# Expert stages: the second product as two short-form products per tile

## The edit

The second product is split as the first one is. The activated chunk goes to a buffer `tmp`; ScalarE copies it, rounded, to `hh`, and VectorE subtracts to get `hl`. GpSimd copies the second weights, rounded, into the left 192 columns of `w2s`, and VectorE puts the low rest into the right 192. TensorE then does two short products per chunk and tile: `hh` by all 384 columns, and `hl` by the left 192. VectorE adds the two halves of the result in PSUM as it takes them out, tile by tile. The result banks and the banks of the first product are 3 each instead of 4 half banks and 4 banks; the raw second weights have 2 buffers instead of 3.

```diff
--- before.py
+++ after.py
@@ -2955,11 +2955,13 @@
         eid = st.sb("eid", [1, NG], I32)
         w1 = st.sb("w1", [P, 2, KC, F])
         w1h, w1l = (st.sb(n, [P, 2, KC, F], F32R) for n in ("w1h", "w1l"))
-        w2 = st.sb("w2", [P, NX, C, D])
+        w2 = st.sb("w2", [P, 2, C, D])
         b1, b2 = st.sb("b1", [P, NX, C]), st.sb("b2", [P, NX, D])
         x = st.sb("x", [P, NX, TG, 2 * P])
         xh, xl = st.sb("xh", [P, 2, KC, N], F32R), st.sb("xl", [P, 2, N], F32R)
-        hT = st.sb("hT", [P, 2, C, N])
+        tmp = st.sb("tmp", [P, 3, N])
+        hh, hl = (st.sb(n, [P, 2, C, N], F32R) for n in ("hh", "hl"))
+        w2s = st.sb("w2s", [P, 2, C, 2 * D], F32R)
         o = st.sb("o", [P, 2, TG, D])
         ident = st.sb("ident", [P, P])
         if add:
@@ -2967,13 +2969,13 @@
             res = st.sb("res", [P, 2, TG, D])
             prob = st.sb("prob", [P, NG])
         ps_t = st.ps("ps_t", [P, KC, S])
-        ps_h = st.ps("ps_h", [P, 4, S])
-        ps_y = st.ps("ps_y", [P, 4, 256])
-        s_x, s_w2, s_b = ([st.sem(f"{n}{u}") for u in range(NX)] for n in ("x", "w2", "b"))
-        s_w1, s_out, s_res = ([st.sem(f"{n}{u}") for u in range(2)] for n in ("w1", "out", "res"))
-        names = "e pr zero xd wh wl wm t xh xs h hc y o pool dve ident".split()
-        (s_e, s_pr, s_zero, s_xd, s_wh, s_wl, s_wm, s_t, s_xh, s_xs, s_h, s_hc, s_y, s_o, s_pool, s_dve,
-         s_ident) = (st.sem(n) for n in names)
+        ps_h = st.ps("ps_h", [P, 3, S])
+        ps_y = st.ps("ps_y", [P, 3, S])
+        s_x, s_b = ([st.sem(f"{n}{u}") for u in range(NX)] for n in ("x", "b"))
+        s_w1, s_w2, s_out, s_res = ([st.sem(f"{n}{u}") for u in range(2)] for n in ("w1", "w2", "out", "res"))
+        names = "e pr zero xd wh wl wm t xh xs h hc hh hl vh vl yt yr o pool dve ident".split()
+        (s_e, s_pr, s_zero, s_xd, s_wh, s_wl, s_wm, s_t, s_xh, s_xs, s_h, s_hc, s_hh, s_hl, s_vh, s_vl, s_yt, s_yr, s_o,
+         s_pool, s_dve, s_ident) = (st.sem(n) for n in names)
         xi = xs_d.rearrange("(g t p) d -> g p t d", t=TG, p=P)
         yo = ys_d.rearrange("(g t p) d -> g p t d", t=TG, p=P)
         hi = add and h_in.rearrange("(g t p) d -> g p t d", t=TG, p=P)
@@ -2999,10 +3001,10 @@
                     sp.dma_start(w1[:, u, 0], w1_d[e][0:P]).then_inc(s_w1[u], 16)
                     sp.dma_start(w1[0:HALF, u, 1], w1_d[e][P:D]).then_inc(s_w1[u], 16)
                     sp.dma_start(w1[HALF:P, u, 1], w1_d[e][P:D]).then_inc(s_w1[u], 16)
+                    if g >= 2:
+                        sp.wait_ge(s_vl, g - 1)
+                    sp.dma_start(w2[:, u], w2_d[e]).then_inc(s_w2[u], 16)
                     u = g % NX
-                    if g >= NX:
-                        sp.wait_ge(s_y, g - NX + 1)
-                    sp.dma_start(w2[:, u], w2_d[e]).then_inc(s_w2[u], 16)
                     if biased:
                         if g >= NX:
                             sp.wait_ge(s_o, g - NX + 1)
@@ -3048,6 +3050,10 @@
                     c.link(pool.tensor_copy(w1h[:, u], w1[:, u]))
                     pool.sem_inc(s_wh, 1)
                     pool.tensor_tensor(w1l[:, u, 0], w1[:, u, 0], w1h[:, u, 0].bitcast(F32), ALU.subtract).then_inc(s_wl, 1)
+                    pool.wait_ge(s_w2[u], (g // 2 + 1) * 16)
+                    if g >= 2:
+                        pool.wait_ge(s_yt, (g - 1) * TG)
+                    pool.tensor_copy(w2s[:, u, :, 0:D], w2[:, u]).then_inc(s_vh, 1)
 
             @block.tensor
             def _(pe):
@@ -3072,9 +3078,9 @@
                     pe.wait_ge(s_wl, g + 1)
                     pe.wait_ge(s_wm, g + 1)
                     for c in range(C):
-                        if g * C + c >= 4:
-                            pe.wait_ge(s_hc, g * C + c - 3)
-                        out, cols = ps_h[:, (g * C + c) % 4, 0:N], slice(c * P, (c + 1) * P)
+                        if g * C + c >= 3:
+                            pe.wait_ge(s_hc, g * C + c - 2)
+                        out, cols = ps_h[:, (g * C + c) % 3, 0:N], slice(c * P, (c + 1) * P)
                         pe.matmul(out, w1h[:, u, 0, cols], xh[:, u, 0], start=True, stop=False)
                         pe.matmul(out, w1h[:, u, 0, cols], xl[:, u], start=False, stop=False)
                         pe.matmul(out, w1l[:, u, 0, cols], xh[:, u, 0], start=False, stop=False)
@@ -3083,15 +3089,18 @@
 
                 def second_product(g):
 
-                    pe.wait_ge(s_w2[g % NX], (g // NX + 1) * 16)
-                    pe.wait_ge(s_hc, (g + 1) * C)
-                    if g >= 1:
-                        pe.wait_ge(s_o, g)
+                    pe.wait_ge(s_vl, g + 1)
+                    pe.wait_ge(s_hl, (g + 1) * C)
                     for t in range(TG):
+                        n, tok = g * TG + t, slice(t * P, (t + 1) * P)
+                        if n >= 3:
+                            pe.wait_ge(s_yr, n - 2)
                         for c in range(C):
-                            m = pe.matmul(ps_y[:, t, 0:D], hT[:, g % 2, c, t * P:(t + 1) * P], w2[:, g % NX, c, :],
-                                          start=(c == 0), stop=(c == C - 1))
-                    m.then_inc(s_y, 1)
+                            pe.matmul(ps_y[:, n % 3, 0:2 * D], hh[:, g % 2, c, tok], w2s[:, g % 2, c, :],
+                                      start=(c == 0), stop=False)
+                            m = pe.matmul(ps_y[:, n % 3, 0:D], hl[:, g % 2, c, tok], w2s[:, g % 2, c, 0:D],
+                                          start=False, stop=(c == C - 1))
+                        m.then_inc(s_yt, 1)
 
                 pe.wait_ge(s_ident, 1)
                 pe.wait_ge(s_zero, 1)
@@ -3118,11 +3127,18 @@
                     if biased:
                         act.wait_ge(s_b[u], (g // NX + 1) * 32)
                     if g >= 2:
-                        act.wait_ge(s_y, g - 1)
-                    for c in range(C):
-                        act.wait_ge(s_h, g * C + c + 1)
-                        act.activation(hT[:, g % 2, c], ps_h[:, (g * C + c) % 4, 0:N], func,
-                                       bias=b1[:, u, c:c + 1] if biased else 0.0).then_inc(s_hc, 1)
+                        act.wait_ge(s_yt, (g - 1) * TG)
+                    for c in range(C + 1):
+                        n = g * C + c
+                        if c < C:
+                            act.wait_ge(s_h, n + 1)
+                            if n >= 3:
+                                act.wait_ge(s_hl, n - 2)
+                            act.activation(tmp[:, n % 3], ps_h[:, n % 3, 0:N], func,
+                                           bias=b1[:, u, c:c + 1] if biased else 0.0).then_inc(s_hc, 1)
+                        if c >= 1:
+                            act.wait_ge(s_hc, n)
+                            act.activation(hh[:, g % 2, c - 1], tmp[:, (n - 1) % 3], ACT.Copy).then_inc(s_hh, 1)
 
                 def store(g):
                     act.wait_ge(s_o, g + 1)
@@ -3159,29 +3175,50 @@
                     dve.tensor_tensor(w1l[0:HALF, u, 1], w1[0:HALF, u, 1], w1h[0:HALF, u, 1].bitcast(F32),
                                       ALU.subtract).then_inc(s_wm, 1)
 
+                def low_w2(g):
+                    u = g % 2
+                    dve.wait_ge(s_vh, g + 1)
+                    dve.tensor_tensor(w2s[:, u, :, D:2 * D], w2[:, u], w2s[:, u, :, 0:D].bitcast(F32),
+                                      ALU.subtract).then_inc(s_vl, 1)
+
+                def low_h(g):
+                    for c in range(C):
+                        n = g * C + c
+                        dve.wait_ge(s_hh, n + 1)
+                        dve.tensor_tensor(hl[:, g % 2, c], tmp[:, n % 3], hh[:, g % 2, c].bitcast(F32),
+                                          ALU.subtract).then_inc(s_hl, 1)
+
                 def put_out(g):
                     u = g % 2
-                    dve.wait_ge(s_y, g + 1)
                     if g >= 2:
                         dve.wait_ge(s_out[u], g // 2 * 16)
-                    full, y = [P, TG, D], ps_y[:, 0:TG, 0:D]
-                    if not biased:
-                        dve.tensor_copy(o[:, u], y).then_inc(s_o, 1)
-                        return
-                    row = bcast(b2[:, g % NX:g % NX + 1, :], full)
-                    if not add:
-                        dve.tensor_tensor(o[:, u], y, row, ALU.add).then_inc(s_o, 1)
-                        return
-                    if g == 0:
+                    if add and g == 0:
                         dve.wait_ge(s_pr, 16)
-                    c.link(dve.tensor_tensor(o[:, u], y, row, ALU.add))
-                    dve.wait_ge(s_res[u], (g // 2 + 1) * 16)
-                    dve.scalar_tensor_tensor(o[:, u], o[:, u], prob[:, g:g + 1], res[:, u], ALU.mult, ALU.add).then_inc(s_o, 1)
+                    if add:
+                        dve.wait_ge(s_res[u], (g // 2 + 1) * 16)
+                    for t in range(TG):
+                        n, to = g * TG + t, o[:, u, t]
```

(16 more changed lines are left out.)

## The computation

```python
# layer 2, three experts, one expert per run of 32 tokens
h = jax.nn.gelu(jnp.einsum('bth,ehf->betf', x, W1) + b1[None, :, None, :], approximate=False)
y = jnp.einsum('betf,efh->beth', h, W2) + b2[None, :, None, :]
# layer 3, attention block, eight experts
h = jax.nn.gelu(xt @ W1[e] + b1[e], approximate=False)
y = h @ W2[e] + b2[e]
# layer 3, feed-forward block, sixteen experts
h = jax.nn.relu(jnp.einsum('becd,edf->becf', expert_in, wi))
expert_out = jnp.einsum('becf,efd->becd', h, wo)
```

## The kernel as it stood

| | before |
|---|---|
| time, median of 3 runs | 4144.36 us |
| lowest, highest | 4141.81, 4167.02 us |
| the profiled execution, its own time | 4161.54 us |
| its span | 4159.8 us |
| PE busy | 3322.1 us (80%) |
| DVE busy | 2426.6 us (58%) |
| ACT busy | 1785.3 us (43%) |
| POOL busy | 1938.5 us (47%) |
| PE busy in 188 us of l3m (3517 to 3705) | 182.80 us |
| DVE, ACT, POOL busy there | 52.57, 75.46, 91.97 us |
| PE busy in 238 us of l4m (3870 to 4108) | 235.04 us |
| DVE, ACT, POOL busy there | 47.11, 65.02, 46.59 us |

### One profiled run, no edit

How to read it: one execution, slowest core, us unless ns; L and a number is a source line. 1 busy time by engine, 2 the same in 40 slices (tenths; PEclk the granted TensorE clock), 3 DMA queues, 4 the chain that set the end, 5 groups by cost and what they waited for, 6 DMA issues and landing times. The chain is left out here.

```text
span 4159.8 us, 54589 instructions
## 1 busy us (share of the span) xinstructions
PE 3322.1 (80%) x18066; PEld 2476.8 (60%) x18066; DVE 2426.6 (58%) x5494; ACT 1785.3 (43%) x3665; POOL 1938.5 (47%) x2767
## 2 busy tenths in 40 slices
PE   4530699999986689969996999999959565976994
PEld 3420455555545578858885555555548565975894
DVE  5779468888887845344443666666742484235221
ACT  2689258888888622202221333333303221431321
POOL 5547257777775444211221555555522254555223
PEclk7555799999998878769998999999969766985997
DMA  4210211111103110022201000000025103841443
GB/s 103 53 39 12 75 24 24 24 24 24 24 22 105 43 39 20 8 80 89 64 24 40 6 14 14 14 18 14 9 76 166 58 24 102 242 128 63 147 137 87
DMA packets 293141, 237.13 MB, mean 57 GB/s; under 512 B 134390, under 2 KB 256010, under 8 KB 292298
## 3 DMA queue, kind: packets, MB, share of 16 engines
q1 hardware_dynamic: 242448, 182.51, 16.1%
q10 hardware_dynamic: 39664, 29.10, 2.3%
q0 software_dynamic: 10752, 22.03, 1.9%
HBM read 156.82 MB, written 76.33 MB: 56 GB/s over the span
## 5 line engine op out<-in xcount | busy, mean ns | idle before, releaser
L732 ACT ACTIVATE l0a_junk<-l0a_ax,l0a_mid 128x768 bf16<-128x768 f32 x448 | 414.7, 927 | 107.7 <-POOL l0a_mid L392 90.3
L1391 ACT ACTIVATE l2a_prob<-l2a_ps_s 128x512 f32<-128x512 f32 x384 | 208.7, 595 | 413.4 <-PE l2a_ps_s L1280 413.4
L883 DVE TENSOR_SCALAR_CACHE_REDUCE l0a_junk<-l0a_ax,l0a_mid 128x768 bf16<-128x768 f32 x320 | 312.8, 1007 | 31.5 <-POOL l0a_mid L392 23.7
L1172 POOL TENSOR_TENSOR l2a_total<-l2a_total,l2a_prob 128x512 f32<-128x512 f32 x192 | 240.7, 1278 | 144.7 <-ACT l2a_prob L1391 144.6
L1438 DVE TENSOR_REDUCE l2a_nmax<-l2a_ps_m 128x1 fp32r<-128x512 f32 x384 | 243.6, 676 | 89.4 <-PE l2a_ps_m L1259 88.4
L850 DVE TENSOR_REDUCE l0a_nmax<-l0a_ps_m 128x2 fp32r<-128x1024 f32 x192 | 234.1, 1219 | 57.7 <-PE l0a_ps_m L532 57.6
L564 PE MATMUL l0a_ps_o<-l0a_prob,l0a_v 128*64 128x512 f32 x768 | 213.6, 635 | 40.0 <-ACT l0a_outT L720 40.0
L367 POOL TENSOR_TENSOR l0a_total<-l0a_total,l0a_prob 128x1024 f32<-128x1024 f32 x96 | 228.2, 2377 | 15.1 <-ACT l0a_prob L713 14.5
L713 ACT ACTIVATE l0a_prob<-l0a_ps_s 128x1024 f32<-128x1024 f32 x192 | 193.8, 1010 | 70.7 <-PE l0a_ps_s L553 70.7
L1172 POOL TENSOR_TENSOR l2a_total<-l2a_prob 128x512 f32<-128x512 f32 x96 | 120.8, 1279 | 220.2 <-ACT l2a_prob L1391 220.2
L1292 PE MATMUL l2a_ps_o<-l2a_prob,l2a_v 128*64 128x512 f32 x768 | 206.5, 617 | 1.3 <-DVE l2a_att L1454 1.0
(11 more groups left out here) (750 smaller groups left out, 9725.8 us busy)
## 6 DMA issues: line engine op xcount, KB each, us to landing
l3m_w<-in_L_attn_W_dram SPq DMA_DIRECT2D x24, 576.0 KB, 3.9
d_l0a_att<-l0a_o SPq DMA_DIRECT2D x7, 1536.0 KB, 5.4
l3m_w<-in_L_attn_W_dram SPq DMA_DIRECT2D x24, 384.0 KB, 4.8
l3m_w<-in_L_attn_W_dram SPq DMA_DIRECT2D x48, 192.0 KB, 5.5
l4m_w<-in_L_ffn_wo_dram SPq DMA_DIRECT2D x16, 576.0 KB, 3.9
l0a_shift<-l0a_nmax SPq DMA_DIRECT2D x384, 0.5 KB, 2.0
l0a_prob<-d_l0a_att SPq DMA_DIRECT2D x4, 1536.0 KB, 6.3
d_l_xs<-l1f_zeros ACTq DMA_DIRECT2D x1, 6144.0 KB, 22.0
```

Of the source, the lines that this page charges most:

```text
L732: return act.activation(junk[:, t], ax[:, b % 2, t, :], ACT.Sign, bias=mid[:, b % 2, t:t + 1], scale=-1.0, accum_out=cnt[:, b % 2, t:t + 1])
L883: return dve.tensor_scalar(junk[:, t], ax[:, b % 2, t, :], mid[:, b % 2, t:t + 1], None, ALU.is_ge, ALU.add, accum_out=cnt[:, b % 2, t:t + 1])
L1172: pool.tensor_tensor(to, pr[:, 0, :] if k == 1 else to, pr[:, k, :], ALU.add).then_inc(s_sum, 1)
L1391: act.activation(prob[:, j % 2, head, t, :], ps_s[:, head], ACT.Exp).then_inc(s_p, 1)
```

## On the chip

The edit cost 1.7% of the run time.

The changed kernel took 4224.64 us (median of 4 runs, 4215.94 to 4230.29) against 4149.44 us (median of 4 runs, 4141.81 to 4167.02) for the kernel before, a ratio of 1.0171 (95% interval 1.0139 to 1.0202). It is slower by 1.7%. The forecast was 4136 us, with a range from 4108 to 4302 us and 0.55 for a change within 1%.

A forecast was written before the change was run, and what follows sets the result against it. TensorE was taken to bound all three stages, but in l3m a longer chain paced by ScalarE takes over after the change. 15 us gained less 7 lost gives 8 us less than 4144: 4136 us, range 4108 to 4302.

The forecast's parts named there:

- a rival of another kind: Second product: 192 columns in short form take 0.325 us, as in long form; time 4298 us; chance one in three.
- a pair of short products: Second product: 384 plus 192 columns cost 0.29 to 0.305 us against 0.325 us for one long-form product.
- the wide product: Second product: the short-form product of 384 columns should cost 0.181 us.
- the narrow one: Second product: the short-form product of 192 columns meets a floor of 0.11 to 0.124 us from loading weights.
- The chain of l3m: l3m: a ScalarE-paced chain before the next first product, 7.7 to 8.4 us, taken as 8.2; 7 us lost over 24 groups.
- ScalarE's two passes a chunk: l3m: ScalarE does two passes per chunk, up to 2 x 0.475 us against 0.62 us of products.
- one exposed low part of h: l3m: a single low part of h counted in the chain, 0.3 us.
- the six pairs of passes: l3m: ScalarE's passes over six chunks in the chain, 5.0 to 5.7 us.
- the low half of the first weights: l3m: this operation counted in the chain after the low part of h, 0.95 us.
- The gain in the 512-token stages: l2f and l4m: cheaper second products save 0.5 to 0.8 us a group, 12 to 20 us over 24 groups, say 15.

## Review

### Why the prediction was wrong

**What the change cost.** The kernel became 1.7% slower (4149 to 4225 us), and the main cause is the work that the split of h and of the second weights puts on VectorE in the stage of 256-token groups, l3m. Its 24 groups took 252.7 instead of 195.1 us. VectorE works through one queue per group: the put-outs of the last results, the low half of the second weights, six low parts of h, the low half of the next first weights, the low part of the next x; and only then may TensorE start the next first product. VectorE's busy time per group there rose from 2.2 to 8.7 us, and TensorE, busy without a gap before, stood still for about 3.7 us before every second group, until VectorE had the low part of the next x. About 2.1 us of the 8.7 us are collisions with GpSimd (an estimate, from the shortest time of each of VectorE's subtractions). With the low parts of h alone left out, the kernel took 1.0011 times the time of before instead of 1.0171, and l3m 203.9 us. With the low half of the second weights alone left out, the ratio was 1.0081 and l3m took 225.0 us. Each removal takes away the work and the collisions of that work with GpSimd together.

**Inside the range by luck.** The measured time lies between 4108 and 4302 us only because the range reached up to a rival of another kind, a short product of 192 columns that runs no faster than the long form. The forecast itself had the kernel 8 us faster, and it became 75 us slower.

**The products: right in their sum.** The prediction took a pair of short products of 384 and 192 columns for 0.29 to 0.305 us against 0.325 us in the long form. The pair takes 0.285 to 0.29 us. Its two terms were off in opposite ways, the wide product 0.20 us and not 0.181, the narrow one 0.09 us and not 0.11 to 0.124. The rival on which the upper end of the range rested, that 192 columns run no faster in short form than in long form, is out: the next start comes 0.09 us after such a product.

**The chain of l3m: the step that failed.** The prediction said 7.7 to 8.4 us per group, "I take 8.2 us", 7 us lost in all. It took ScalarE's two passes a chunk as the pace and set down one exposed low part of h at 0.3 us. With the low parts of h left out the stage does run at 8.1 us, and VectorE then waits for ScalarE's last rounded chunk, so that chain is real. That its length agrees is in part luck: the six pairs of passes took 4.2 us and not 5.0 to 5.7, and the low half of the first weights behind them 1.81 us and not 0.95, as GpSimd was subtracting at the same time. What was missing is VectorE as a queue of its own. It has six low parts at 0.68 us, where the sum had one at 0.3, and the low half of the second weights (1.85 us) in front of them, which the sum didn't have at all; and as three buffers of the activated chunk tie ScalarE to VectorE, the two passes couldn't run ahead. The real pace is 10.4 us on average, and the term is 58 us instead of 7. The busy times of the profile before had shown room on VectorE (52.57 of 188 us in l3m); adding the new operations up per group, by the 0.95 us for 64 x 768 elements and 0.42 us for 128 x 256 of that profile, gives 1.4 us for the weights, 2.5 us for h and 0.6 us for a second pass of put-outs on top of the 2.2 us of before: nearly 7 us in a group of 7.9 us, before any wait.

**The collision with GpSimd: not in the sum.** Low parts of h took 0.68 us on average in l3m, where the shortest took 0.41: about 0.9 us each in the groups of 11.3 us, and 0.42 us in those of 9.0 us. With GpSimd's subtraction for the first weights left out they took 0.49 us, and the group 1.2 us less (ratio 1.0048, l3m 223.8 us). That is about half of what a group of l3m lost (7.9 to 10.4 us), from one of GpSimd's three passes. It overlaps with the other parts: the removals together give back more than was lost, so they don't add up. How the loss divides between the added work and the collisions isn't shown.

**Buffers: a part, not the cause.** With six buffers of the activated chunk instead of three, l3m fell by 17 us only (ratio 1.0080), and VectorE was then 95% busy.

**The gain in the 512-token stages: right in l4m's products, missing in its time.** The prediction booked 15 us gained in l2f and l4m. l4m stayed at 15.7 us a group, as the fourth tile waits for the bank of the first and VectorE comes to that put-out late; a gain of 1 us a group was lost again in one wait. With the first put-out moved ahead in VectorE's order, and nothing else changed, l4m took 14.7 us a group (258.0 to 246.3 us), l2f fell from 147.3 to 136.5 us and l3m rose by 6.0 us (ratio 1.0144). The change to three banks, each released by a put-out in the middle of the second product, was in the diff and not in the sum. In l2f the late put-out also delays the residual's load and with it the next weights, which is why it lost 14 us where l4m lost 2.

**The gain on TensorE by itself.** It doesn't make the kernel faster to speak of: with the split of h and VectorE's low half of the second weights left out from the third group of each stage on, the ratio was 0.9992 (0.9973 to 1.0012). l3m then took 197.7 us, as the next first product waits for the first weights, which GpSimd and VectorE split one after the other, and l2f keeps its loop through the transfers.

**What stays open.** How l3m's loss divides between VectorE's new work and its collisions with GpSimd: no run took all collisions away. And how much of the 58 us is due to TensorE's lower clock (below) wasn't measured by itself. An estimate of the most that it can be in the first products: at 0.50 some 14 starts are 0.213 us apart instead of 0.120 us, 1.3 us in every second group, 16 us over twelve such groups.

### What to carry to other kernels

When a product is made cheaper by splitting its operands, the sum must have a line for each engine that makes the parts: add its new operations up per group, at the measured time per element, and compare with the group's length, before looking at TensorE. Then follow the in-order queue of that engine for what TensorE waits for: an operation needed next, standing behind work that is needed only a group later, turns spare time into a wait. And when results that had a bank each now share banks within one product, the engine that empties them has a deadline inside it; moving one put-out ahead took back 12 us in l4m, and cost 6 us in l3m, where VectorE's queue was the loop.

### What the hardware showed

**TensorE's clock after a gap.** Stretches of the changed kernel in l3m: the second product, the start of the first product that follows the 3.6 us gap, and its end. The columns are length, busy time of TensorE's products, its weight loads, VectorE, ScalarE and GpSimd, granted clock, DMA share and GB/s.

```profile
3602.20:3605.90 3.70, 3.70 (x27) 3.50 (x25) 2.71 (x4) 2.08 (x7) 1.24 (x1) 1.00 0.92 230
3609.50:3612.40 2.90, 2.86 (x13) 2.87 (x14) 2.54 (x5) 0.80 (x2) 2.31 (x2) 0.50 0.08 20
3612.50:3615.50 3.00, 3.00 (x26) 3.00 (x26) 2.26 (x5) 2.88 (x10) 0.00 (x0) 0.98 0.36 60
```

The granted clock was 1.00, fell to 0.50 after the gap and came back. At 0.50 the starts of the 256-column products are 0.213 us apart, else 0.120 us. Over 160 us of l3m the clock was 0.90, where it was 1.00 before. The two levels are those that the Trainium skill names in "TensorE: Matmul & The Clock Gate", section "What's actually happening" (1.2 and 2.4 GHz); the trace agrees with them.

**VectorE and GpSimd in each other's way.** Timelines of the changed kernel, VectorE and then GpSimd, both of which start at 3640.38 us:

```profile
3640.38 2.68 DVE L3181 TENSOR_TENSOR l3m_w2s<-l3m_w,l3m_w2s 128x1152 fp32r<-128x1152 f32 x1
```

```profile
3640.38 1.47 POOL L3050 CAST l3m_w1h<-l3m_w 128x1536 fp32r<-128x1536 f32 x1
```

The shortest time of this VectorE operation is 1.36 us. Here it took 2.68 us, which is 1.36 us and nearly the 1.47 us of GpSimd's copy. In l4m it is the other way round: VectorE began at 3966.42 us and took 1.52 us, and the same copy of GpSimd, begun at 3966.68 us, took 2.59 us:

```profile
3966.42 1.52 DVE L3181 TENSOR_TENSOR l4m_w2s<-l4m_w,l4m_w2s 128x1152 fp32r<-128x1152 f32 x1 [0.53 <-POOL l4m_w2s L3056]
3966.68 2.59 POOL L3050 CAST l4m_w1h<-l4m_w 128x1536 fp32r<-128x1536 f32 x1
```

In both cases the second to get through took its own time and about what was left of the other's (1.32 us of 1.47, and 1.12 us where 1.10 were left), so it waited rather than ran slowly. That is what the Trainium skill states in "SBUF — State Buffer", section "SBUF: two separate sides": the shared pair of ports is "an **exclusive lock**, not a bandwidth split", and it names VectorE operations with two inputs in SBUF against a GpSimd operation that reads SBUF; the trace agrees, with the numbers above. Subtractions that take one input from PSUM, those of x, took 0.41 and 0.43 us at 3608.56 and 3609.00 us, while GpSimd's copy of 1.47 us ran from 3608.51 us; in the kernel before they took 0.42 and 0.43 us.

**No floor for a narrow product.** Transposes of 128 columns start 0.109 us apart, and a floor of that size was expected for the short product of 192 columns. The next product starts 0.08 to 0.09 us after it, and 0.20 us after one of 384 columns, so the pair costs 0.286 us. At the pace of the 512-column products (0.233 us each) its 576 columns would cost 0.262 us.
